# Fifty-seven fp32 products with the identity written as TensorE transposes, in an eight-layer audio tower

### Which function is being tuned?

```python
h = _L0_tok_ref(x, ...)                       # 9 taps, 64 -> 128 channels, tanh, relu
h = h + _L0_attn_ref(_layernorm(h), ...)      # 8 heads of 32x32 complex decaying states
h = h + _L0_ffn_ref(_layernorm(h), ...)       # 16 experts, each takes its top-k frames; softmax affinities
h = h + _L1_attn_ref(_layernorm(h), ...)      # selective scan, 256 channels x 32 states, layer norm at its end
h = h + _L1_ffn_ref(_layernorm(h), ...)       # 8 experts of 512, top 2, a layer norm for each expert's result
h = h + _L2_attn_ref(_layernorm(h), ...)      # 8 heads of 16, full softmax attention
h = h + _L2_ffn_ref(_layernorm(h), ...)       # sines and cosines by table, silu
h = h + _L3_attn_ref(_layernorm(h), ...)      # window of 128 frames, one head
h = h + _L3_ffn_ref(_layernorm(h), ...)       # 8 experts of 512, top 2
```

### What does the change do?

Each product `matmul(out, data, ident, start=True, stop=True)` becomes `transpose(out, data, ident)`: the operands, the output slices, the order and the semaphores are the same. It is made at seven places, which issue 57 of them: 27 in the norms (nine norms of three chunks), 3 for the affinities, 3 for the rows, 6 for the gates, 6 for the maxima, 6 for the inverse denominators, 6 for the probabilities.

```diff
@@ LayerNorm.tensor
-            ins = nc.tensor.matmul(g.ps[:, self.SPREAD_BANK, c * DIM:(c + 1) * DIM],
-                                   self.std[:, c:c + 1].broadcast_to([DIM, DIM]), g.ident[:, :], start=True, stop=True)
+            ins = nc.tensor.transpose(g.ps[:, self.SPREAD_BANK, c * DIM:(c + 1) * DIM],
+                                      self.std[:, c:c + 1].broadcast_to([DIM, DIM]), g.ident[:, :])
@@ expert_choice (affinities)
-                ins = nc.tensor.matmul(g.ps[0:96, TURN_BANK, c * DIM:(c + 1) * DIM], aff[:, c, :], g.ident[:, :],
-                                       start=True, stop=True)
+                ins = nc.tensor.transpose(g.ps[0:96, TURN_BANK, c * DIM:(c + 1) * DIM], aff[:, c, :], g.ident[:, :])
@@ top_two (rows, then gates)
-                    ins = nc.tensor.matmul(g.ps[:, ROWS_BANK, c * DIM:(c + 1) * DIM], x[:, c * DIM:(c + 1) * DIM], g.ident[:, :],
-                                           start=True, stop=True)
+                    ins = nc.tensor.transpose(g.ps[:, ROWS_BANK, c * DIM:(c + 1) * DIM], x[:, c * DIM:(c + 1) * DIM], g.ident[:, :])
...
-                        ins = nc.tensor.matmul(g.ps[0:experts, LOGIT_BANK, c * DIM:(c + 1) * DIM], gates[:, c, :], g.ident[:, :],
-                                               start=True, stop=True)
+                        ins = nc.tensor.transpose(g.ps[0:experts, LOGIT_BANK, c * DIM:(c + 1) * DIM], gates[:, c, :], g.ident[:, :])
@@ full_attention (maxima, then inverse denominators)
-                    ins = nc.tensor.matmul(g.ps[:, PV_BANKS[n], c * DIM:(c + 1) * DIM], neg_max[:, c, n, :], g.ident[:, :],
-                                           start=True, stop=True)
+                    ins = nc.tensor.transpose(g.ps[:, PV_BANKS[n], c * DIM:(c + 1) * DIM], neg_max[:, c, n, :], g.ident[:, :])
...
-                    ins = nc.tensor.matmul(g.ps[:, PV_BANKS[n], (c + 1) * DIM:(c + 2) * DIM],
-                                           rden_wide[:, c, :, :].rearrange("p r b -> p (r b)"), g.ident[:, :],
-                                           start=True, stop=True)
+                    ins = nc.tensor.transpose(g.ps[:, PV_BANKS[n], (c + 1) * DIM:(c + 2) * DIM],
+                                              rden_wide[:, c, :, :].rearrange("p r b -> p (r b)"), g.ident[:, :])
@@ window_attention (probabilities)
-                    ins = nc.tensor.matmul(g.ps[:, TURN_BANKS[c], j * DIM:(j + 1) * DIM], probs[:, c, j * DIM:(j + 1) * DIM],
-                                           g.ident[:, :], start=True, stop=True)
+                    ins = nc.tensor.transpose(g.ps[:, TURN_BANKS[c], j * DIM:(j + 1) * DIM], probs[:, c, j * DIM:(j + 1) * DIM],
+                                              g.ident[:, :])
```

### Where does the old version spend its time?

The page is one execution under the profiler, slowest core; times in us unless marked ns, Lnnn a source line. Parts: engine busy times, 40 slices in busy tenths (PEclk is TensorE's granted clock), DMA queues, the critical chain, the costliest instruction groups (busy, mean ns, idle before and its releaser), DMA issues. The chain is left out here.

```text
span 642.5 us, 11310 instructions; the slowest of 8 cores (630.5 to 642.5 us)
## 1 busy us (share of the span) xinstructions
PE 539.5 (84%) x4178; PEld 317.8 (49%) x4178; DVE 464.4 (72%) x889; ACT 305.5 (48%) x712; POOL 261.9 (41%) x291
## 2 busy tenths in 40 slices
PE   6878889899899779994688889999898477789993
PEld 4534444444444446561243437778644211257783
DVE  6558999999999974646999993578562899723211
ACT  4460865644650005237465550533225599965540
POOL 4987899988875622005666650111200000000000
PEclk9799999999999999886688888899969755599997
DMA  6002100010010005800000000000070000000000
GB/s 149 13 1 84 64 14 14 3 24 3 1 25 2 2 2 163 257 1 1 0 1 1 1 1 1 0 2 2 2 244 20 0 1 1 1 1 1 0 1 12
DMA packets 10872, 17.86 MB, mean 28 GB/s; under 512 B 4321, under 2 KB 9410, under 8 KB 10050
## 3 DMA queue, kind: packets, MB, share of 16 engines
q1 hardware_dynamic: 10818, 17.15, 9.2%
HBM read 15.45 MB, written 0.19 MB: 24 GB/s over the span
## 5 line engine op out<-in xcount | busy, mean ns | idle before, releaser
L800 POOL TENSOR_TENSOR phz_driven<-phz_u,phz_drive 128x736 f32<-128x736 f32 x64 | 103.4, 1620 | 22.4 <-PE ps L587 19.9
L603 PE MATMUL ps<-phz_back,ident 64*64 64x184 f32 x1024 | 54.3, 326 | 15.6 <-DVE phz_z L959 15.2
L920 DVE TENSOR_TENSOR_SCAN ps<-phz_decays,ps 128x400 f32<-128x400 f32 x64 | 63.7, 995 | 2.7 <-DVE ps L943 0.2
L587 PE MATMUL ps<-phz_driven,ident 64*64 64x184 f32 x1024 | 57.3, 337 | 8.6 <-POOL phz_driven L800 6.3
L1361 POOL TENSOR_TENSOR ssm_h<-ssm_u,ssm_b_lane 128x734 f32<-128x734 f32 x31 | 50.6, 1633 | 26.1 <-ACT ssm_b_lane L1337 26.1
L934 DVE TENSOR_TENSOR phz_back<-ps,phz_turn 128x736 f32<-128x736 f32 x64 | 59.2, 924 | 2.2
L2030 PE MATMUL ps<-wave_wav,wave_pick 128*32 128x367 f32 x256 | 41.5, 796 | 19.5 <-ACT wave_wav L2056 19.5
L196 ACT ACTIVATE phz_prod<-phz_turn,phz_starts 128x46 f32<-128x46 f32 x224 | 51.9, 331 | 9.2 <-POOL phz_turn L133 9.2
L587 PEld LDWEIGHTS ps<-phz_driven,ident 64*64 64x64 f32 x1024 | 33.8, 132 | 43.7 <-issue 21.7
L1282 PE MATMUL ps<-ssm_hc,ident 128*128 128x367 f32 x128 | 54.5, 559 | 0.0
L1439 DVE TENSOR_TENSOR_SCAN ssm_h<-ps,ssm_h 128x734 f32<-128x734 f32 x32 | 53.6, 1679 | 0.8 <-POOL ssm_h L1361 0.8
(11 more groups left out here) (443 smaller groups left out, 994.8 us busy)
## 6 DMA issues: line engine op xcount, KB each, us to landing
moe_w<-in_moe_w SPq DMA_DIRECT2D x4, 2048.0 KB
moe_w<-in_moe_w SPq DMA_DIRECT2D x2, 1024.0 KB, 6.3
phz_drive<-phz_drive SPq DMA_DIRECT2D x16, 92.0 KB, 2.2
phz_wk<-in_wk_w SPq DMA_DIRECT2D x1, 512.0 KB
phz_wq<-in_wq_w SPq DMA_DIRECT2D x1, 512.0 KB
moe_gamma<-in_moe_gamma SPq DMA_DIRECT2D x1, 512.0 KB
moe_b<-in_moe_b SPq DMA_DIRECT2D x1, 512.0 KB
tok_w<-in_tok_kernel SPq DMA_DIRECT2D x1, 256.0 KB, 3.6
```

The lines of the kernel that those rows point to most:

```text
L587: ins = nc.tensor.matmul(rows_of_blocks()[to * HALF:(to + 1) * HALF, x, :, :, TERMS:].rearrange("p a k c -> p k a c"), g.ident[rows, rows] ...
L603: ins = nc.tensor.matmul(out[to * HALF:(to + 1) * HALF, :].rearrange("p (a c) -> p a c", c=SPAN), g.ident[rows, rows], back[n % 2][rows, x ...
L800: nc.gpsimd.tensor_tensor(driven[n % 2][:, :, :, :], u[h % 2][:, :, c * SPAN:(c + 1) * SPAN].unsqueeze(1).broadcast_to(shape), g.drive_tab ...
L920: nc.vector.tensor_tensor_scan(g.ps[:, STATE_BANK, 0:2 * SCANNED], decays[n // SPANS % 2][:, :, :, :].rearrange("p t k c -> p (t k c)"), b ...
```

### How long did it take before?

| | value |
|---|---|
| time, median of 3 runs | 642.72 us (640.9 to 644.97) |
| profiled execution: span of its slowest core, core 0 | 642.5 us (the middle one of the three times is 642.72) |
| spans of the 8 cores | 630.5 to 642.5 us |
| mean granted TensorE clock, core 0 / core 3 | 0.877 / 0.925 |
| TensorE matmul busy | 539.5 us (84%), 4178 instructions |
| TensorE weight loads busy | 317.8 us (49%), 4178 instructions |
| VectorE / ScalarE / GpSimd busy | 464.4 / 305.5 / 261.9 us |

### What was expected?

The prediction took TensorE to be on the path nearly everywhere the change acts. Four fifths of 6.4 to 9.6 us gave 5 to 8 us, less a little lost clock: 642.7 - 5.7 = 637.0 us, range 632.5 to 642.5.

### What happened to the run time?

The kernel now needs 0.7% less time.

The changed kernel takes 638.42 us (median of 21 runs) where the kernel before takes 642.72 us. The ratio is 0.993, with a 95% interval of 0.9907 to 0.9954: 0.7% of 642.7 us, or 4.5 us, less (3.0 to 6.0 by the interval). Runs in which one die (four of the cores) was clearly slower than the other are left out of ratios and averages.

What follows compares the result with a forecast made beforehand.

Steps and rivals of the forecast that it cites:

- A transpose is one instruction in place of two: At all 57 turns, each identity product's two matmul instructions were expected to become one, 114 instructions before the change.
- 6.4 to 9.6 us saved on TensorE: Over 57 turns: 6.4 us if the remaining instruction keeps its length, 9.6 us if it is also half as long.
- 0.112 us for one instruction: Back to back, one 128-column instruction takes 2.68 / 24 = 0.112 us at full clock; a product costs about 0.22 us.
- Four fifths of it on the path: Of the TensorE saving over all turns, four fifths was put on the path: 5 to 8 us.
- held back the probabilities: Window attention: part won't shorten the end, as two thirds of the probabilities come while the VectorE is still normalising.
- held back the maxima: Full attention: part won't shorten the end, as maxima run at 399 ns each in a busy stretch, mostly beside other waits.
- Offset by a little lost clock.: Around each norm, shorter groups leave a slightly longer gap, though fillers stay; the 5 to 8 us is offset, unsized.
- falls to 5 where TensorE is little busy: Granted clock is 9 to 10 tenths in much of the span and 5 where TensorE is little busy.
- The way to the other side: After nine norms, transposes don't hold the clock: 24 us lost against 6 saved, about 660 us; slower by over 1%: 0.09.

### Why was the prediction right, and which term was mis-sized?

The forecast was 637.0 us, 5.7 us less, in a range of 632.5 to 642.5 us; measured were 638.4 us, 4.5 us less by the ratio. The kernel is faster because each of the 57 turns is one TensorE instruction in place of two. What stood behind the forecast, point by point:

- **A transpose is one instruction in place of two, and that is what makes the kernel faster.** Right, and the main cause of the 4.5 us. TensorE's matmul instructions fell from 4178 to 4121, by exactly the 57 turns. A group of three in a norm fell from 0.95 to 0.56 us, a group of gates from 0.75 to 0.33 us. With each transpose issued twice, the norm's group took 0.88 us and the kernel 0.9977 of the time before (0.9955 to 1.0), against 0.993 (0.9907 to 0.9954) with each issued once. The Trainium skill, "Perfetto Trace Analysis", section "Transposes", asks for the transpose operation wherever a product is only a turn; this case agrees, with 4.5 us for 57 of them.
- **6.4 to 9.6 us saved on TensorE.** Right as a range, with both of its prices off: the forecast took 0.112 us for one instruction from a group of 24 on the experts' path, but in the turns it is 0.135 us. So a product cost 0.27 us behind others, not 0.22 us; a transpose costs 0.143 us, about the old length of one instruction, and 57 of them save 57 x (0.27 - 0.143) = 7.2 us. The factor is 1.9. The Trainium skill, "TensorE: Matmul & The Clock Gate", section "Terms", states that transpose mode makes fp32 4 times faster; where weights are loaded for each turn, as here, this case measures 1.9.
- **Four fifths of it on the path.** Somewhat too low: it was nine tenths. Between cores with about the same granted clock the layers became shorter by 0.8 us (expert choice), 0.9 (scan with its closing norm, by the medians), 1.0 (first top-two experts), 0.4 (sines), 0.7 (window attention), 1.0 (second top-two experts) and 1.3 us (full attention, 42.7 us before and 41.4 us with transposes and the added fillers described below, in cores where the layer's own low stretch, at half clock while TensorE waits for the maxima, took some 7 us). With 0.4 us for the norm of the first attention, which these layers leave out and which is counted as another norm, that is 6.5 of 7.2 us. The forecast held back the probabilities, most of which come while the VectorE is still normalising, and that was right: they went from 1.58 to 1.36 us at full clock, 0.22 us for six turns. It also held back the maxima, because an instruction of theirs took 399 ns "in a busy stretch". That length was the clock and not the work: core 0 was granted 0.51 there, and in the five cores where the low stretch began later or was missing the median was 275 ns. Of the two groups of maxima one stood on the chain of waits, with 0.88 us as products and 0.49 us as transposes (core 1, with the added fillers).
- **"Offset by a little lost clock."** This is the mis-sized term. The forecast gave it no size; four fifths of 6.4 to 9.6 us are 5.1 to 7.7 us, with a middle of 6.4 us, so its 5.7 us leaves 0.7 us for it. It cost more. In six of eight cores of the profiled run TensorE fell to 1.2 GHz in the window attention, where it waits 2.3 us for the VectorE: on core 0 the probabilities took 1.52 us and the products behind them 2.51 in place of 1.34 us, and the layer took 14.4 to 14.8 in place of 13.3 us in the six. In eight of eight it fell at the end of the full attention, which cost some 0.8 us there and in the layer behind (43.2 + 70.2 us, against 43.0 + 69.6 us in a core held by added transposes). Neither fall was in any core before. So it is about 2 us in the layers of six cores and 0.8 us in two. With 12 filler products (products that nobody reads) added in the three waits ahead of these places, 2 and 2 around the last inverses of the full attention and 8 ahead of the probabilities, no core fell, and the ratio was 0.9913 (0.9888 to 0.9938) in place of 0.993: 1.1 us at the end of the kernel, though the intervals overlap. The same fillers in the unchanged kernel gave 0.9999. That the end shows less than the layers may be because the cores granted 0.81 of the clock from some 256 to 420 us (the 0.81 stretch), which set the time, fall less often. Only one run bears on this, the one with all old fillers as transposes: one of four such cores fell in the window attention, and all four of the others. The layers' 6.5 us also stand against 5.6 us that the kernel with the 12 fillers gained; what takes the rest is open.
- **The clock "falls to 5 where TensorE is little busy".** Misread. In the slices of the profile page that have 5, TensorE is busy for seven tenths; at half clock each instruction takes longer. The new fall in the window attention came behind a wait of 2.3 us, and shows there as no more than an 8 in place of a 9 in one slice of 16 us.
- **The way to the other side: transposes don't hold the clock as products do, 660 us.** This did not happen, and the cause it named is refuted. With 19 transposes in place of the 12 products as fillers in the three waits the clock stayed at 2.4 GHz in all eight cores, as with products, and the ratio was 0.9911 (0.9882 to 0.994). With all fillers that the kernel already had made into transposes, two for each product, the mean granted clock of cores without the 0.81 stretch was 0.909 to 0.912 in the profiled run, against 0.912 to 0.920. The Trainium skill, "TensorE: Matmul & The Clock Gate", "Part 4: PE-mode transpose", states that the full clock doesn't engage for transposes, which don't count as busy the same way; here the measurement decides against it, for fp32 transposes of 128 columns. The falls came because TensorE had less to do around its waits: they were gone when fillers of either kind took the time that was saved, and all but one were gone when each transpose was issued twice. With only the norms changed the clock also fell in the window attention, in four of eight cores, although the layer's probabilities were still turned by products.

Why one core falls and its neighbour doesn't, with the same instructions, is open; no run tests it. It makes small savings uncertain. With only the norms' turns as transposes, and the 12 fillers, nine groups were 0.39 us shorter each (3.5 us). But the full attention's own low stretch took 14 us in every core in place of 0, 7 or 14 us, that layer lost 1.3 us, and the kernel gained 1.1 us (ratio 0.9983, 0.9971 to 0.9994). With only the norms' turns as transposes and no fillers, cores without the 0.81 stretch took 628.7 us against 633.2 us before, and cores with it 640.0 against 639.8 us: the gain was real, and the cores that set the time did not have it.

### What carries over to other kernels?

An fp32 product with the identity that only turns data is two instructions and 0.27 us; as a transpose it is one and 0.143 us, with nothing else to change. After any saving, look at the granted clock right behind TensorE's waits, such as the one of 2.3 us here: the work saved can let it fall, and a few filler products or transposes inside the wait can hold it, here at no cost (0.9999 in the unchanged kernel). Compare layers, core by core at equal granted clock, before trusting a difference of two spans: here they differed by 10 us, of which the change was less than half.

### What did the runs show of the hardware that was not expected?

- Transposes of fp32 hold the clock: 13 of them in a wait of 2.3 us kept 2.4 GHz in eight of eight cores, where six of eight had fallen without.
- A granted clock of 0.81 from 256 to 420 us on some cores and not on others of the same run costs 9.1 us (212.1 against 203.0 us). At least one core had it in 14 of 19 runs of the changed kernel and in all 24 of the kernel before.
- A change of 0.39 us in each norm lengthened a low-clock stretch in the full attention, whose waits for the maxima weren't touched, to 14 us in all eight cores, where it had been 7 us in five of them, 14 us in two and missing in one.
